# New orders of the steps of the second phase in a two-layer decoder kernel on one core

### What does this kernel compute?

```python
x = x + _L0_attn_ref(_layernorm(x), ...)    # gated delta rule, with convolutions
x = x + _L0_xattn_ref(_layernorm(x), ctx)   # two attentions of 16 heads, each with an MLP
x = x + _L0_ffn_ref(_layernorm(x), ...)     # attention across sequences, norm, 8 experts, top 2, norm
x = x + _L1_attn_ref(_layernorm(x), ...)    # causal attention of 16 heads
x = x + _L1_xattn_ref(_layernorm(x), ...)   # 8 dense experts, gated by given weights
x = x + _L1_ffn_ref(_layernorm(x), ...)     # 8 experts, top 2
```

```python
h = relu(tok @ w1[e].T + b1[e]) @ w2[e].T + b2[e]   # 128 -> 512 -> 128
moe_out = moe_out + combine[:, e:e + 1] * h
```

### What does the change do?

Five strings in `ORDER["last"]`, one for each engine, are replaced; `ORDER["one"]`, the steps, their instructions and their waits stay as they are. The new strings come from a schedule that counts the duration of a transfer by its packets. In `pe`, `act`, `dve` and `pool` digits 0 to 3 are the four streams; 4 is the routing in `act`; 4 and 5 are the gather of results and 6 the routing in `dve`; 4 and 5 are the gather of results and 6 to 9 the row fetches in `pool`. In `sp` 0 to 3 are the weight loads, 4 to 7 the tile stores, 8 the loads for the dense experts, 9 the output stores, a and b the stores and loads of rows between blocks. The first digit of a generator only starts it. The diff, with `sp` whole and the first and last line of each other string:

```diff
     "last": {
         "pe":
-            "013123120013230113132003101212002113011300223100321102212203330211013221001123303120011213230223213110330100212221333310100212232311233102000303001011"
...
-            "1111102222023233000220200333311222102201113333010000033112120122111301133333331111313111333333110003113112111333331133113333",
+            "110010332213302311210330110210202131103212031300201120221203330211013120201123303121231130200231223010331100212221333310112203223133211002300000310011"
...
+            "2122211122101211312220022220002011133001312222211000111300000311330013113321333333111101001133031331111133113331113133333333",
...
         "act":
-            "041130322131200321130113330010121112200203013321102132031220000113133122202200110311232100211320300332211203022333322131130012123311101220021333121143"
...
-            "133100331313313233121113323231133214102032103103121030312031032023030231032321133010202302112023101203131313",
+            "111000133303132223213011031010121022020031132111233002211000101223310222002333011131220021123030332211323200332233110011122133110011223311222133321000"
...
+            "333113131132233132133323211332110012033312013010244031013230321030232103230133210203130212102231021033101313",
...
         "dve":
-            "441051533022113300112200311322100033112230021122001313121200313112102033211210030223210331230003121362266666666666666660630112233300111230230011622233"
...
-            "02331011033232311113332010022020123324024410211055512202304134420103551544343115351351041324435155344455544455544455545",
+            "111133330000112222001332203111120000112222001333311212031311120003221233000231112230123331021366666166000333062226623600111123266663666011623122222333"
...
+            "33110303133021110203120233220011301324440222155512444203021100444135551033113555121344431055533444555444555444555444555",
...
         "pool":
-            "376495012802311301323020211101103002223233111111000212231031132002230323233220300311110777788889989899896968668099181010111177000227323020300736762623"
...
-            "4559554474474455555544444455554554444455555544444455554455445555444444555555444544455555",
+            "003322111301223011110002220233331111110002223311131002202333222200033330111199778898998866677889800096110919886981110002227723330003776227726333662262"
...
+            "4494455549444474475555554445554944555555444444555555444444555555444444555555444444555555",
...
         "sp":
-            "64589a02137baaaaaaaab2233262637372626372626372367621137376aa6771515001504a150415aaa04888a81504a4015041532320b51404bb8804158015488370418532678401573882"
-            "604237615880413578204632670145731526042601435775646457aaaaaaaaaaaa22a00262626aa1162a332651045126047351405104373762154051370432676240513704730426376204"
-            "73402653711540736237155137042604621537269042651041956240739615473991753193754596759799999999",
+            "aaaaaaaaabb222333266627736732267327263326672113767366a17171555000a101445a50aa4a10a88145085840514018524302a435b04b840188b810545781380321580744368528011"
+            "76287330481247656057324861031552047652740134467656457a2aaaa2aaaaaa006a2a2662aa11323a160521564643201435701075235406413672510370425671304747043232630717"
+            "25730736544130524517610632472361760214650225699749145600315356173154377456574799999999999999",
     },
```

More of the change, by code:

```diff
@@ L205 @@
         "pe":
-            "013123120013230113132003101212002113011300223100321102212203330211013221001123303120011213230223213110330100212221333310100212232311233102000303001011"
-            "120213320030112300102000231123221332011231232222222322232223323333332323333222322222232223232333333302323322322222201022222321313321233333232222222032"
-            "231222233333131003303333330022101122222223323222203333013311232333130111101231113111232102031300111132211123301230223300000000310001111112000010211110"
@@ L209 @@
[L209 to L216, removed]
@@ L217 @@
-            "000111110210200000002202311101132222211013003100011333333110221100001000011111100003003333331313333331112222212112112201103100011000301033333333000031"
-            "033331322220202202111122020000303111333313010331300000003333032300201222002000022223322203303333222330000330033030322000200202223333333311110010111110"
-            "100033333333222222332223323333111111111111131131333333302300100000100202222222000222000011122201120020333322233332220300022111202200021121112111200021"
-            "1111102222023233000220200333311222102201113333010000033112120122111301133333331111313111333333110003113112111333331133113333",
@@ L221 @@
-        "act":
-            "041130322131200321130113330010121112200203013321102132031220000113133122202200110311232100211320300332211203022333322131130012123311101220021333121143"
[L223 to L227, removed]
-            "133100331313313233121113323231133214102032103103121030312031032023030231032321133010202302112023101203131313",
@@ L229 @@
-        "dve":
-            "441051533022113300112200311322100033112230021122001313121200313112102033211210030223210331230003121362266666666666666660630112233300111230230011622233"
[L231 to L236, removed]
-            "02331011033232311113332010022020123324024410211055512202304134420103551544343115351351041324435155344455544455544455545",
@@ L238 @@
-        "pool":
-            "376495012802311301323020211101103002223233111111000212231031132002230323233220300311110777788889989899896968668099181010111177000227323020300736762623"
-            "276332622233633779666677797886697999688978968879867986444455554444450045554014154512200101411552552325022355454304540035555543335441114424224555555544"
-            "440445400550053335550450404444400555522254544422445455215115254222050404114434433151411144435553322233330000011103332222222112102200011122211113303001"
-            "113332223333222222233300011100222000001133331300101113233331113330788899666888899777681837897676868979676977696969977668888969689679897799867648444554"
-            "4559554474474455555544444455554554444455555544444455554455445555444444555555444544455555",
+            "110010332213302311210330110210202131103212031300201120221203330211013120201123303121231130200231223010331100212221333310112203223133211002300000310011"
@@ new lines @@
+            "120322133230110001002123123130002221233321122222222332223323332223323222333223322033203222333223333322333320222223222222122111330322332333022222222332"
+            "222130233330133331103322303230022222112233223220333331113322013132331111121001331113322101121033100132211213320302211000300000001101330110211110021030"
+            "000132201110003300011111020111200111000013103110000001000111001100000011001000110000101100011000010033030111000221030000010002111113300312033331100110"
+            "003122110003320221331132211021000003303331113131222322332232022203330011313110121210033111110122003003332133330003220221233033311222100022033113330023"
@@ new lines @@
+            "101123202203211133112221002203223331200301113001002211201113300220113022012332200211112102223000002232200311000011331133330000001111110002222021012010"
+            "333003321212130000001022020000211003220000110301101002231102220002232213123002230331122211000120102331210112121221221222110333030221321330033032223303"
+            "223332300321133332313003200000111000103310002120030210123331003302210030220103031300222102112223223200022030112322211331121221221211133221233133132211"
+            "123111222331321132111203332332113012303022311132102132201330132210222123002212122212221003320011020232211202112213330213302211031220110231100022230201"
@@ new lines @@
+            "020013021013301312203021330112110211331233320033032231133133322222003300002232230030322320202303232232302302022332111031002122333100320030101030102203"
+            "030130010210331001100311001131133111001100133033113311001303003333131312213111233233223222221321223232213223232222222232221121233311222133000100002201"
+            "111100211003102222200311022121111002331033302000333111012212113332230001301112102213300000000111221100101130000333303331100322223321311121303220023330"
+            "010001110003322113201103333220300221000333303200003330002233033211312330000320332232000111100322223020330313322113332330010300223332232022233333331122"
@@ new lines @@
+            "200113130011330120030330330113112333133222001111101133100220200002113012222223333332322001130100003322112220111200113330322032211301113300202200220202"
+            "2122211122101211312220022220002011133001312222211000111300000311330013113321333333111101001133031331111133113331113133333333",
+        "act":
+            "111000133303132223213011031010121022020031132111233002211000101223310222002333011131220021123030332211323200332233110011122133110011223311222133321000"
+            "301100200311123213231032100104412002312313221100033112222333232030322011300220311000300223001132222133323122230033322223313300220332210331022103310001"
```

(20 more changed lines are left out.)

### Where does the old version spend its time?

One profiled execution on the slowest core, in us unless ns is written; L12 is line 12 of the kernel. 1 busy time (PEld: TensorE's weight loads), 2 busy tenths in 40 slices (PEclk: granted clock), 3 DMA queues, 4 the chain that ended last, 5 costly groups with the idle time before them and its releaser, 6 DMA issues.

```text
span 2347.8 us, 66815 instructions
## 1 busy us (share of the span) xinstructions
PE 1951.5 (83%) x27216; PEld 1613.4 (69%) x27216; DVE 1579.2 (67%) x4301; ACT 1222.7 (52%) x2811; POOL 958.7 (41%) x1176
## 2 busy tenths in 40 slices
PE   6789888899898988999796797584989998969772
PEld 5667676676776766777574677573777887868762
DVE  7588778888778877797578256575887668542222
ACT  5347765578755765568563353242445553524430
POOL 3532245422554225432443442426774221343445
PEclk9999999999999999999997798796999999989986
DMA  4000000000000000000100457991110000149863
GB/s 139 6 4 2 2 3 5 4 2 1 3 6 4 2 2 4 6 3 2 37 9 12 124 174 214 203 303 60 28 30 10 6 4 10 49 142 308 268 206 110
DMA packets 98049, 147.33 MB, mean 63 GB/s; under 512 B 32016, under 2 KB 72464, under 8 KB 97488
## 3 DMA queue, kind: packets, MB, share of 16 engines
q1 hardware_dynamic: 88656, 124.43, 17.2%
q0 software_dynamic: 9088, 18.63, 3.2%
HBM read 126.43 MB, written 16.58 MB: 61 GB/s over the span
## 4 chain that ended last, share of the span: by engine, by line
PE 57%; DVE 21%; issue 7%; ACT 7%; POOL 3%; another core or an unknown queue 3%; DMA 1%; POOLq 0%; SPq 0%; DVEq 0%; ACTq 0%
PE PS L2118 6%; PE PS L2102 5%; PE PS L1593 4%; PE PS L680 4%; PE PS L1587 4%; PE PS L1066 3%; DVE mx L1060 2%; DVE P L1062 2%; PE PS L1081 2%; PE PS L1042 2%; PE PS L1166 2%; PE PS L1183 2%; PE PS L1031 2%; PE PS L1145 2%
## 5 line engine op out<-in xcount | busy, mean ns | idle before, releaser
L2132 ACT ACTIVATE wh<-PS,we 128x128 f32<-128x128 f32 x624 | 176.4, 375 | 272.9 <-PE PS L2102 201.0
L2000 POOL DMA_INDIRECT wx<-x,INV x156 | 152.5, 978 | 250.5 <-PE PS L2109 134.2
L2118 PE MATMUL PS<-we,wh 128*128 128x128 f32 x1248 | 185.9, 294 | 45.4 <-DVE wxT L2150 32.6
L1060 DVE TENSOR_REDUCE mx<-PS 128x8 f32<-128x512 f32 x256 | 174.7, 683 | 59.0 <-PE PS L1042 30.9
L2102 PE MATMUL PS<-wxT,we 128*128 128x128 f32 x1248 | 181.5, 295 | 34.8 <-issue 26.2
L646 POOL TENSOR_TENSOR xrs<-xrs,Cs 128x2 f32<-128x2 f32 x112 | 78.7, 703 | 319.1 <-DVE xrs L638 317.9
L2118 PEld LDWEIGHTS PS<-we,wh 128*128 128x128 f32 x1248 | 167.4, 205 | 55.9 <-DVE wxT L2150 41.8
L2102 PEld LDWEIGHTS PS<-wxT,we 128*128 128x128 f32 x1248 | 167.4, 209 | 39.5 <-issue 34.4
L1066 PE MATMUL PS<-Cs,P 128*128 128x128 f32 x1024 | 160.3, 290 | 34.0 <-ACT P L1482 20.7
L1062 DVE TENSOR_TENSOR P<-PS,mx 128x512 f32<-128x512 f32 x256 | 177.0, 691 | 8.8
L1623 ACT ACTIVATE eh<-PS 128x256 f32<-128x256 f32 x256 | 95.2, 384 | 152.4 <-PE PS L1587 139.8
(11 more groups left out here) (352 smaller groups left out, 5086.7 us busy)
## 6 DMA issues: line engine op xcount, KB each, us to landing
we<-in_wf SPq DMA_DIRECT2D x78, 578.0 KB
we<-in_wl SPq DMA_DIRECT2D x78, 578.0 KB
yf<-wy SPq DMA_DIRECT2D x78, 64.0 KB
ys<-wy SPq DMA_DIRECT2D x78, 64.0 KB
x<-X SPq DMA_DIRECT2D x32, 128.0 KB, 1.8
R<-in_wa SPq DMA_DIRECT2D x1, 3072.0 KB, 14.7
wx<-x,INV POOLq DMA_INDIRECT x156
X<-in_x SPq DMA_DIRECT2D x4, 512.0 KB, 14.9
```

What stands on the lines that cost most here:

```text
L1060: e.tensor_reduce(A.mx[r], S3, AX, ALU.max).then_inc(*o.inc())
L2000: e.indirect_dma_start(out=WB[s].x[q // NS % NX], out_offset=None, in_=x1[k], in_offset=bass.IndirectOffsetOnAxis(ap=INV[k % NH][:, q - T0 ...
L2118: i = e.matmul(ps(s, 0)[:, 0:128], B.h[:, 128 * f:128 * f + 128], w[:, 644 + 128 * f:772 + 128 * f], f == 0, f == 3)
L2132: i = e.activation(B.h[:, 128 * f:128 * f + 128], ps(s, 1)[:, 128 * f:128 * f + 128], ACT.Relu, bias=w[:, 512 + f:513 + f])
```

### How long did it take before?

| | before |
|---|---|
| time, median of 3 runs | 2344.16 us (2337.71 to 2347.23) |
| profiled execution: its own time, its span | 2349.64 us, 2347.8 us |
| busy: TensorE (PE), weight load (PEld) | 1951.5 us (83%), 1613.4 us (69%) |
| busy: VectorE (DVE), ScalarE (ACT), GpSimd (POOL) | 1579.2, 1222.7, 958.7 us |
| DMA packets, moved | 98049, 147.33 MB |
| chain that ended last: PE, DVE, issue, ACT, POOL | 57%, 21%, 7%, 7%, 3% |

### Did it help?

The kernel now needs 3.0% more time.

The new orders take 2412.9 us, the median of 8 runs (2407.0 to 2420.3), where the kernel before took 2343.9 us in 8 runs of the same session (2337.7 to 2349.2): 1.030 times, 95% interval 1.0279 to 1.0316, so 69 us slower.

A forecast was written before the change was run, and what follows sets the result against it. The prediction took transfers to limit the expert stretches and TensorE the part between; a fifth of 114 us of TensorE idle time, 23 us, came off 2344 us, giving 2321 us, range 2280 to 2364 us.

The forecast's parts named there:

- Only idle time can move, since the instructions stay: Whole kernel: same instructions and waits, only second-phase order differs, so no engine's busy time is removed; idle time can move.
- Between the stretches TensorE is the limit and no order helps: Between the two expert stretches: TensorE is 88 to 98% busy and itself the limit, so no order helps.
- In the stretches the transfers are the limit: Expert tile stretches: transfers set most of TensorE's idle time; a fifth is recoverable, 23 us.
- TensorE's 114 us of idle time: TensorE's idle time from 1450 to 1650 us (38 and 33) and 2050 to 2250 us (21 and 22), together.
- A DMA share of 0.9 in one slice: From 1450 to 1550 us: DMA engines 0.90 busy at 219 GB/s, TensorE busy 62 us of 100.
- The prediction's 45 MB of weights in a stretch: Each expert stretch: 78 weight blocks of 578 KB, at 219 GB/s an estimated 206 us that no order takes away.
- Dearer transfers as the reason for a gain: Expert stretches: an order with dearer transfers can start weight loads earlier and put ready work before tiles awaiting weights.
- The strongest way to the other side, 2375 us: Strict in-order engines: wrong durations put late steps ahead of ready ones; slower by over 0.5% had chance 0.24.
- two more stalls of 13 us: Part of the slower case: two stalls more, like the 13.2 us before the first tiles and 13.3 us among them.
- 5 us for output stores in the tail: Tail: six more output stores issued after the last tile's store, 0.8 MB at 149 GB/s, add five us.

### Why was the prediction wrong?

The prediction gave 2321 us (2280 to 2364) for new orders of the same instructions; the kernel took 2412.9 us. The main cause of the 69 us is the new orders inside the two stretches where the 156 expert tiles run: with the new orders put there alone, into the kernel before, it took 60 us more (1.0255 times), and with the old orders put back there alone the new kernel was 13 us from the old one (1.006 times).

- *Only idle time can move, since the instructions stay.* The instructions did stay, but the busy time did not: in the two stretches TensorE idles 40 us more, and its busy time for nearly the same products grows by 25 us, a term that the prediction put at nothing. The granted clock, a mean over the two levels of 1.2 and 2.4 GHz, went from 0.89 to 0.85 in the last stretch; there the engine had idled 76 instead of 48 us, and one second product took 307 instead of 294 ns on the mean. The Trainium skill ("TensorE: Matmul & The Clock Gate", What's actually happening) says that the throttled clock is the default and that activity releases it; this trace agrees, with a clock that falls where idle time grows. The clock is not all of it. In the two stretches 63 us of TensorE's busy time before, and 96 us after, lie where the granted clock is at its lower level, at which the tiles' products start 0.21 instead of 0.11 us apart (medians); so the clock accounts for some 16 of the 25 us, an estimate. Another 7 us of busy time came back at about the same granted clock (0.89 and 0.85) when a tile's four second products were kept together.
- *Between the stretches TensorE is the limit and no order helps.* Its time held: 497 us before, 498 us after.
- *In the stretches the transfers are the limit, so that most of TensorE's 114 us of idle time there waits for them, and an order with dearer transfers wins a fifth of it back, 23 us.* This is the step that failed. A DMA share of 0.9 in one slice was read as the limit of both stretches. The products that need a tile's weights first (L2102) waited 29.0 of the 60.5 us that TensorE idled in the first stretch before, but 5.0 of the 47.9 us in the last: about half, a tenth, and a third of the two stretches' 108 us together. With the new orders they waited 16.3 us in the first stretch and 16.9 us in the last: the first gained 13 us, and the last lost 12. After the change a weight load still lands 4.3 us after its issue (4.4 before), and the DMA engines are less busy than before (0.67 instead of 0.78 in the last stretch). What grew are waits between engines: TensorE's second products 45 us (from 15.1 to 32.7 us in the first stretch, from 29.3 to 57.5 us in the last), ScalarE before its step on first products 75 us, VectorE before its step on second products 48 us. Of TensorE's 40 us more of idle time 32 passed while another tile's product already had all that it needs (66 us before, 98 us after, in both stretches), so that the order decided what it waited for, and a new order could lengthen the wait as well as shorten it. The prediction's 45 MB of weights in a stretch are 46 MB (78 loads of 591,872 bytes), which changes nothing in its sum.
- *Dearer transfers as the reason for a gain.* The cost of a weight load turned out not to decide between the two sets of orders. With a second transfer of the same size behind every weight load, so that the DMA engines were 0.92 to 0.96 busy under the old orders, the new orders still lost 63 us (2529.0 against 2466.4 us): they waited 124 instead of 142 us for the weights, but 74 instead of 35 us at the second products. With a third order of the DMA issues alone the new kernel got nothing back (1.033 times).
- *The strongest way to the other side, 2375 us: late steps ahead of ready ones, two more stalls of 13 us, and 5 us for output stores in the tail.* The mechanism fits and the sum was too small. The tail did not grow (39.5 and 40.3 us), although 14 instead of 8 output stores come behind the last tile's store, so its 5 us did not come. Longer pieces without work on the chain did, about 20 us more of them where it had 26: in the first stretch a third one, of 11.6 us, beside the two that the chain before has too, and in the last stretch these (start us, us, what), where the three longest before were 6.9, 5.1 and 4.9 us:

```profile
2265.05 8.86 another core or an unknown queue
...
2319.38 11.21 another core or an unknown queue
...
2346.27 7.92 issue
```

The sum lacked the many shorter waits and the longer busy time. That the long pieces are late steps ahead of ready ones is not shown for each: in the longest, TensorE's first products are on record as done at 2322.9 us, ScalarE takes its next step at 2330.6 us on a release that the profile cannot name, and TensorE waits for ScalarE (start us, us, what):

```profile
2321.80 1.06 PE L2102 MATMUL PS<-wxT,we 128*128 128x128 f32 x8
2331.30 1.01 PE L2118 MATMUL PS<-we,wh 128*128 128x128 f32 x3 [8.44 <-ACT wh L2132]
```

```profile
2330.62 1.14 ACT L2132 ACTIVATE wh<-PS,we 128x128 f32<-128x128 f32 x4 [12.18 <-remote]
```

How the loss divides among the engines: the orders disagree more with each other. ScalarE takes neighbouring tiles in another order than TensorE at 28 places instead of 1, and VectorE at 31 instead of 12. With a third order of TensorE's steps alone, inside the two stretches, the new kernel took 1.019 times the old one (25 us back), with one of ScalarE's and VectorE's steps alone 1.023 times (17 us back), with a tile's four second products kept together on TensorE 1.025 times (about 10 us back). None of these gave back the whole loss. The counts of places do not follow the times: with the third order of TensorE's steps they stand at 28 and 28, and 25 us came back. The Trainium skill ("Trainium Architecture — The Big Picture", Inside one NeuronCore) says that each engine has its own instruction stream and that they synchronize only through semaphores; this trace agrees: in the last stretch after, TensorE idled 54 us while a product further on in its stream was ready. Open stays why the schedule came out so: which duration in it was wrong was not tried one by one. That the misfit of the three engines' orders causes the whole loss in the stretches is argued, not shown: no run lays the orders of the three anew together.

### What carries over to other kernels?

A high DMA share does not show that a stretch waits for transfers: look, stretch by stretch, at the wait of the line that needs the transferred data first (here 29 of 60 us of idle time in one stretch and 5 of 48 us in the other). Whether other work was ready while the engine idled tells that the order has a part in the wait, not what the wait is for. Where several engines with fixed orders hand short tiles to each other, the orders are one joint thing; laying them anew changes every meeting between them, and can lose as well as gain. To find where a new order loses, put it into one stretch alone, and then the reverse: here this placed 60 of 69 us in two runs.

### What did the runs show of the hardware?

Twice the weight traffic cost far less than its share: 92 MB more (156 transfers of 0.59 MB, from main memory to main memory) lengthened the old kernel by 133 us, where the 219 to 273 GB/s of the busiest slices before would have made it 340 to 420 us. With it the two stretches moved 311 and 357 GB/s, so the 223 and 252 GB/s of the kernel before were not the most that the DMA engines move; that loads into on-chip memory alone could go faster is not shown, as the added transfers go from main memory to main memory. And idle time on TensorE did not come alone: with 40 us more of it in the two stretches, nearly the same products also took 25 us more busy time, some 16 us of it, by the estimate above, owed to the lower level of the granted clock.
